# Attention of a small transformer block: queries and keys transposed once a tile and spread through memory, and the mask added by VectorE

**Profile.** How to read it: one execution, slowest core, us unless ns; L and a number is a source line. 1 busy time by engine, 2 the same in 40 slices (tenths; PEclk the granted TensorE clock), 3 DMA queues, 4 the chain that set the end, 5 groups by cost and what they waited for, 6 DMA issues and landing times.

```text
span 328.4 us, 6322 instructions
## 1 busy us (share of the span) xinstructions
PE 310.3 (94%) x1924; PEld 263.4 (80%) x1924; DVE 204.2 (62%) x549; ACT 165.5 (50%) x383; POOL 164.1 (50%) x170
## 2 busy tenths in 40 slices
PE   4999999989999999979999899999999999999995
PEld 4987556669888888868788788999998999989773
DVE  0256548889988888998988269678512232222476
ACT  0201544796766677475443674424253456554273
POOL 2001555735988778568002257777683345532351
PEclk9999999999999999999997999999999999999999
DMA  7581611112411111129523366564642366671563
GB/s 244 177 311 55 240 36 58 55 56 86 151 49 47 46 47 46 48 74 411 226 98 96 96 179 197 151 172 124 178 137 104 89 200 205 186 221 63 177 200 94
DMA packets 19959, 44.57 MB, mean 136 GB/s; under 512 B 2292, under 2 KB 12210, under 8 KB 19676
## 3 DMA queue, kind: packets, MB, share of 16 engines
q1 hardware_dynamic: 16380, 36.36, 34.0%
q0 software_dynamic: 2400, 6.56, 6.5%
q10 hardware_dynamic: 1152, 1.32, 1.3%
HBM read 37.01 MB, written 7.22 MB: 135 GB/s over the span
## 4 chain that ended last, share of the span: by engine, by line
PE 58%; SPq 16%; DMA 10%; DVE 9%; POOL 3%; issue 3%; ACT 1%; DVEq 1%; POOLq 0%; ACTq 0%
SPq L353 13%; PE banks L1674 12%; PE banks L1683 11%; PE banks L1588 11%; PE banks L1367 8%; PE banks L1412 5%; DMA vrep_sb<-v_rows 3%; PE banks L1417 3%; DVE h_sb L1355 2%; PE banks L1581 2%; DMA v_rows<-v_sb 2%; SPq L360 2%; DMA qk_sb<-y_rows 2%; PE banks L1661 2%; PE banks L1623 1%
## 5 line engine op out<-in xcount | busy, mean ns | idle before, releaser
L1674 PE MATMUL banks<-qn_sb,w_sb 128*128 128x128 f32 x400 | 49.0, 276 | 0.8 <-issue 0.8
L1674 PEld LDWEIGHTS banks<-qn_sb,w_sb 128*128 128x128 f32 x400 | 46.7, 192 | 1.3 <-issue 1.2
L1683 PE MATMUL banks<-w_sb,sq_sb 128*128 x200 | 47.1, 379 | 0.0
L531 POOL DMA_INDIRECT y_rows<-pT_sb,sidx_sb x25 | 24.8, 992 | 42.6 <-DVE pT_sb L1288 42.0
L525 POOL DMA_INDIRECT qn_sb<-z_rows,gidx_sb x25 | 26.7, 1068 | 37.4 <-DVE gidx_sb L1190 20.6
L723 ACT ACTIVATE qn_sb<-banks,col_sb 128x128 f32<-128x128 f32 x50 | 20.1, 454 | 42.2 <-PE banks L1661 42.2
L1288 DVE TENSOR_TENSOR pT_sb<-banks,p_sb 128x256 f32<-128x256 f32 x25 | 10.6, 425 | 48.3 <-PE banks L1683 42.3
L1683 PEld LDWEIGHTS banks<-w_sb,sq_sb 128*128 128x128 f32 x200 | 36.7, 190 | 4.3
L734 ACT ACTIVATE sq_sb<-banks,col_sb 128x128 f32<-128x128 f32 x100 | 31.3, 364 | 15.2 <-PE banks L1674 12.3
L1367 PE MATMUL banks<-patch_sb,wtok_sb 128*128 128x252 f32 (+1 forms) x120 | 26.1, 380 | 4.3 <-DMA wtok_sb<-in_w_tok 4.3
L1367 PEld LDWEIGHTS banks<-patch_sb,wtok_sb 128*128 128x128 f32 x120 | 22.7, 206 | 6.6 <-DMA wtok_sb<-in_w_tok 4.3
(11 more groups left out here) (251 smaller groups left out, 640.3 us busy)
## 6 DMA issues: line engine op xcount, KB each, us to landing
w_sb<-in_w SPq DMA_DIRECT2D x25, 512.0 KB
w_sb<-in_w SPq DMA_DIRECT2D x1, 4096.0 KB, 12.5
vrep_sb<-v_rows SPq DMA_DIRECT2D x33, 114.0 KB
patch_sb<-in_patches SPq DMA_DIRECT2D x3, 756.0 KB, 4.5
qk_sb<-y_rows SPq DMA_DIRECT2D x10, 224.0 KB, 5.7
v_rows<-v_sb SPq DMA_DIRECT2D x11, 114.0 KB
z_rows<-h_sb SPq DMA_DIRECT2D x11, 114.0 KB
out_rows<-h_sb SPq DMA_DIRECT2D x10, 112.0 KB
```

The lines of the kernel that those rows point to most:

```text
L531: pool.indirect_dma_start(out=y_dram, out_offset=bass.IndirectOffsetOnAxis(ap=sidx_sb[:, j:j + 1], axis=0), in_=ys_sb[:, s * D:(s + 1) * D ...
L1674: last = nc.tensor.matmul(bank[2 + 2 * s + c // 2][:, (c % 2) * 128:(c % 2 + 1) * 128], w1_sb[:, w0:w0 + 128], xsT_sb[:, (2 * s + k) * 128 ...
L1683: last = nc.tensor.matmul(bank[6 + s][:, 0:D], hidT_sb[:, s * HID + k * 128:s * HID + (k + 1) * 128], w2_sb[:, ds(e * 4 * D + k * D, D)], ...
```

**Starting point.**

| what | value |
|---|---|
| time, three runs | 328.62, 330.31, 331.7 us |
| span of the profiled execution | 328.4 us |
| PE busy | 310.3 us, 94% |
| DVE busy | 204.2 us, 62% |
| ACT busy | 165.5 us, 50% |
| POOL busy | 164.1 us, 50% |
| granted TensorE clock, 70 to 142 us | 1.00 |
| share of the 16 DMA engines, 88 to 142 us | 0.12 to 0.16 |
| SPq L353 (`load_v`) in the chain that ended last | 13% of the span |

**Computes.**

```python
q = (x @ Wq.T).reshape(N, L, H, D).transpose(0, 2, 1, 3)
k = (x @ Wk.T).reshape(N, L, H, D).transpose(0, 2, 1, 3)
v = (x @ Wv.T).reshape(N, L, H, D).transpose(0, 2, 1, 3)
q = _layernorm(q, gq, bq)
k = _layernorm(k, gk, bk)
scores = jnp.einsum('nhld,nhmd->nhlm', q, k) * SM_SCALE
scores = jnp.where(causal, scores, NEG)
attn = jax.nn.softmax(scores, axis=-1)
out = jnp.einsum('nhlm,nhmd->nhld', attn, v)
out = out.transpose(0, 2, 1, 3).reshape(N, L, EMB)
return out @ Wo.T + bo
```

**Modification.**

`qn_sb` gets q and k of a tile once, in 512 columns, by one multiplication on GpSimd, and PE transposes it in four pieces of 128 columns into one bank instead of sixteen pieces of 96 into four. ScalarE writes the result with scale and bias into a staging area in three instructions, and VectorE no longer takes part in this. SyncE stores the staging area to memory (one transfer, 256 runs of 342 elements), and loads it back in six transfers a tile, two for each image, each of 32 partitions by 8 pairs, in runs of 38 elements (queries) or 76 (keys). `qd_sb` and `kc_sb` hold three tiles instead of two, and the turning runs three tiles ahead instead of two. The mask matmul, its operands and their copies are gone; VectorE adds the mask to the scores in their bank before it takes the maximum. The loop over tiles is unrolled on each engine, and the bank of the transposed output moves.

```diff
+        qk_dram = nc.dram_tensor("qk_rows", (QRING, 2 * 128, QKW), fp32, kind="Internal").ap()
...
+            def store_qk(t):
+                if t == 0:
+                    sp.wait_ge(q_cleared, 3)
+                sp.wait_ge(stage_set, t + 1)
+                if t >= QRING:
+                    sp.wait_ge(d_qk[t % QRING], 96 * (t // QRING))
+                sp.dma_start(qk_dram[t % QRING].rearrange("(h p) c -> p h c", h=2), stage(t)).then_inc(d_stage[t % 2], 16)
+
+            def load_qk(t):
+                sp.wait_ge(d_stage[t % 2], 16 * (t // 2 + 1))
+                if t >= QRING:
+                    sp.wait_ge(scored, 2 * (t - QRING + 1))
+                s = t % QRING
+                rows = qk_dram[s].rearrange("(n r) c -> r n c", r=32)
+                for i in range(IPT):
+                    r = slice(32 * i, 32 * i + 32)
+                    qd = qd_sb[r, s * NH // 2 * T:(s + 1) * NH // 2 * T].rearrange("p (n m) -> p n m", m=T)
+                    sp.dma_start(qd[:, :, SEQ * i:SEQ * (i + 1)], rows[:, :, SEQ * i:SEQ * (i + 1)]).then_inc(d_qk[s], 16)
+                    sp.dma_start(kc_sb[r, s * CH:(s + 1) * CH].rearrange("p (n c) -> p n c", c=2 * SEQ),
+                                 rows[:, :, T + 2 * SEQ * i:T + 2 * SEQ * (i + 1)]).then_inc(d_qk[s], 16)
+
             for t in range(NT):
+                if t in (8, 9, 10):
+                    store_qk(t - 8)
                 sp.wait_ge(v_kept_cr, t + 3)
                 if t >= RING:
                     sp.wait_ge(d_v[t % RING], 16 * (t // RING))
                 sp.dma_start(v_dram[t * T:(t + 1) * T, :], v_sb[0:T, t * D:(t + 1) * D]).then_inc(d_v[t % RING], 16)
                 if 1 <= t <= RING:
                     load_v(t - 1)
+                if t in (8, 9, 10):
+                    load_qk(t - 8)
             sp.dma_start(aT_sb[:, :], gens_t).then_inc(d_gen, 16)
-            for t in range(RING, NT):
-                load_v(t)
+            for t in range(3, NT):
+                store_qk(t)
+                if t + 1 < NT:
+                    load_v(t + 1)
+                load_qk(t)
...
+            def keep_qk(t):
+                act.wait_ge(qk_turned, t + 1)
+                if t >= 2:
+                    act.wait_ge(d_stage[t % 2], 16 * (t // 2))
+                nc.scalar.activation(stage(t)[:, :, 0:T], bank[2][:, 0:2 * T].rearrange("p (h m) -> p h m", h=2), ACT.Identity,
+                                     scale=col(C_GQ), bias=col(C_BQ))
+                src = bank[2][:, 2 * T:4 * T].rearrange("p (h i m) -> p h i m", h=2, i=IPT)
+                dst = stage(t)[:, :, T:QKW].rearrange("p h (i a m) -> p h i a m", i=IPT, a=2)
+                for a in range(2):
+                    last = nc.scalar.activation(dst[:, :, :, a, :], src, ACT.Identity, scale=col(C_GK + a), bias=col(C_BK + a))
+                last.then_inc(stage_set, 1)
...
                     dve.wait_ge(scored, 2 * t + hf + 1)
+                    nc.vector.tensor_tensor(sc, sc, mask8, ALU.add).then_inc(max_set, 1)
+                    dve.wait_ge(max_set, 4 * t + 2 * hf + 1)
                     nc.vector.tensor_reduce(mx, sc, AX.X, ALU.max).then_inc(max_set, 1)
...
+            def turn_qk(t):
+                pe.wait_ge(qkn_set, t + 1)
                 if behind(t, 1):
+                    pe.wait_ge(stage_set, t)
+                for n in range(4):
+                    at = t % 2 * 2 * D + n * 128
+                    last = nc.tensor.transpose(bank[2][:, n * T:(n + 1) * T], qn_sb[0:T, at:at + 128], identT)
+                last.then_inc(qk_turned, 1)
+
+            def scores(t):
+                pe.wait_ge(d_qk[t % QRING], 96 * (t // QRING + 1))
                 for hf in range(2):
                     pe.wait_ge(shifted_cr, 2 * t + hf + 1)
-                    nc.tensor.matmul(bank[4 + hf][0:T, 0:CH // 2], idb_sb[0:T, :], mask8, start=True, stop=False, skip_group_check=True)
                     for n in range(4):
-                        q0, k0 = (s * NH // 2 + 4 * hf + n) * T, s * CH + (4 * hf + n) * 2 * SEQ
+                        q0, k0 = (t % QRING * NH // 2 + 4 * hf + n) * T, t % QRING * CH + (4 * hf + n) * 2 * SEQ
                         last = nc.tensor.matmul(bank[4 + hf][0:T, n * 2 * SEQ:(n + 1) * 2 * SEQ], qd_sb[0:96, q0:q0 + T],
-                                                kc_sb[0:96, k0:k0 + 2 * SEQ], start=False, stop=True, skip_group_check=True)
+                                                kc_sb[0:96, k0:k0 + 2 * SEQ], start=True, stop=True, skip_group_check=True)
                     last.then_inc(scored, 1)
```

More of the change, by code:

```diff
@@ L28 @@
 CH = NH * SEQ
-RW = NH * IPT
 RING = 4
+QRING = 3
+QKW = 3 * T
 E, HID = 8, 512
@@ L86, in early_sb @@
                 return early.enter_context(nc.sbuf_tensor(name, [128, width], dt))
-            qd_sb = early_sb("qd_sb", 2 * NH // 2 * T, fp32)
-            kc_sb = early_sb("kc_sb", 2 * CH, fp32)
+            qd_sb = early_sb("qd_sb", QRING * NH // 2 * T, fp32)
+            kc_sb = early_sb("kc_sb", QRING * CH, fp32)
             vrep_sb = early_sb("vrep_sb", RING * IPT * D, fp32)
@@ L97, in vit_kernel @@
         con_sb = sb("con_sb", NCONST)
-        idb_sb = sb("idb_sb", T, bf16)
-        maskb_sb = sb("maskb_sb", SEQ, bf16)
         h_sb = sb("h_sb", NT * D)
@@ L107, in vit_kernel @@
         qn_sb = sb("qn_sb", 2 * IPT * D)
-        kn_sb = sb("kn_sb", 2 * IPT * D)
+        kn_sb = sb("kn_sb", 2 * 512)
         p_sb = sb("p_sb", E * D + G * 512)
@@ L150, in vit_kernel @@
         a_sb, aT_sb = patch_sb[:, 0:G * 512], wqkv_sb
+        stage_sb = patch_sb[:, G * 512:G * 512 + 4 * QKW]
         tmp_sb = p_sb[:, 2 * CH:2 * CH + 2 * IPT * D]
@@ L199, in vit_kernel @@
         d_out = sem("d_out")
-        consts_set, half_set = sem("consts_set"), sem("half_set")
+        half_set = sem("half_set")
         dve_chain, pool_chain = sem("dve_chain"), sem("pool_chain")
@@ L208, in vit_kernel @@
             sem("qk_made"), sem("v_made"), sem("qk_squared_cr"), sem("v_kept_cr"), sem("ss_set_cr"))
-        rs_set, qn_set, kn_set, q_turned, k_turned = sem("rs_set"), sem("qn_set"), sem("kn_set"), sem("q_turned"), sem("k_turned")
-        q_kept, ka_kept, kv_kept, v_spread = sem("q_kept"), sem("ka_kept"), sem("kv_kept"), sem("v_spread")
+        rs_set, qkn_set, qk_turned = sem("rs_set"), sem("qkn_set"), sem("qk_turned")
+        stage_set, v_spread = sem("stage_set"), sem("v_spread")
+        d_stage = [sem("d_stage0"), sem("d_stage1")]
+        d_qk = [sem(f"d_qk{n}") for n in range(QRING)]
         scored, shifted_cr, max_set, probs_set = sem("scored"), sem("shifted_cr"), sem("max_set"), sem("probs_set")
@@ L278, in parts, with attn_tiles, stage, att_bank @@
             return [(2, T)] + ([(0, 2)] if lead else [])
[L280 to L287, removed]
-                step(t, t % 2)
[L290 to L302, removed]
+        def attn_tiles(step):
+            for t in range(NT):
+                step(t, t % 2)
+        def stage(t):
+            return stage_sb[:, t % 2 * 2 * QKW:(t % 2 + 1) * 2 * QKW].rearrange("p (h c) -> p h c", h=2)
+        def att_bank(t):
+            return bank[2][:, 0:2 * T] if t >= NT - 2 else bank[1][:, 256:256 + 2 * T]
         def ahead(t, n):
-            return not isinstance(t, int) or t + n < NT
+            return t + n < NT
         def behind(t, n):
-            return not isinstance(t, int) or t >= n
+            return t >= n
         EARLY = 4
@@ L446, in norm @@
                 if t >= 2:
[L447 to L455, removed]
+                    pool.wait_ge(qk_turned, t - 1)
+                pool.tensor_tensor(qn_sb[0:T, t % 2 * 2 * D:(t % 2 + 1) * 2 * D].rearrange("p (g d) -> p g d", d=HD),
+                                   qk_sb[0:T, t * 2 * D:(t + 1) * 2 * D].rearrange("p (g d) -> p g d", d=HD),
+                                   rs_sb[0:T, t * 2 * NH:(t + 1) * 2 * NH].unsqueeze(2).broadcast_to([T, 2 * NH, HD]),
+                                   ALU.mult).then_inc(qkn_set, 1)
             def spread(t):
@@ L483, in refine @@
                 link(pool.tensor_scalar(u, u, -0.5, 1.5, ALU.mult, ALU.add))
-                rs = rs_sb[0:T, IPT * a:IPT * b].rearrange("p (n i c) -> p n i c", i=IPT, c=2)
-                r, u = [x.rearrange("p (n c) -> p n c", c=2).unsqueeze(2).broadcast_to([T, (b - a) // 2, IPT, 2]) for x in (r, u)]
-                pool.tensor_tensor(rs, r, u, ALU.mult).then_inc(rs_set, 1)
+                pool.tensor_tensor(rs_sb[0:T, a:b], r, u, ALU.mult).then_inc(rs_set, 1)
                 pool.wait_ge(rs_set, 2)
@@ L492, in _ @@
             norm(2)
-            norm_k(2)
+            spread(1)
             norm(3)
-            spread(1)
-            norm_k(3)
             refine()
+            norm(4)
             def powers(n, a, b):
@@ L508, in _ @@
                     gather_images(t - 1)
-                if 1 <= t < NT - 3:
-                    norm(t + 3)
-                    norm_k(t + 3)
+                if 1 <= t < NT - 4:
```

(151 more changed lines are left out.)

**Outcome.** New time over old: 1.1453, so slower.

The changed kernel takes 378.0 us (median of 4 runs, 376.24 to 378.93) against 329.54 us before (328.62 to 331.7): a ratio of 1.1453, 95% interval [1.1397, 1.1509]. The profiled execution took 376.24 us, with a span of 374.4 us against 328.4 us: 46.0 us more.

The account below looks back on a forecast made before the run. The prediction took attention as bound equally by its engines and SyncE's queue, at about 7.1 us a tile. Seven more transfers a tile and a later start add 35 to 65 us, taken as 50: 330 + 50 = 380 us, range 352 to 408.

Parts of the forecast that it names:

- the sum for the queue: SyncE's queue in attention: the last load ends 35 to 65 us later than the last value load before; 50 us taken.
- Bound as much by SyncE's queue: Attention before the change: the queue issues 21 value loads in 49.69 us, 7.1 us a tile, the engines' pitch too.
- The queue's own work, which adds rather than hides: SyncE's queue: seven more transfers a tile, 0.41 to 0.82 us each, add up; pitch from 7.1 to 10 to 13 us.
- The start: Tile 0's store waits behind tile 7's stored values, near 78 us; landings there took 6.14 us.
- The engines' gain: VectorE loses 2.3 us of key copies, gains 0.9 us of mask additions: about 1.4 us a tile, some 15 us.
- The way to the other side: If 2.37 us is busy engines draining, new transfers slip in beside value loads: about 325 us; chance 0.04 (faster over 1%).

**Why the prediction came near, and which of its steps failed.**

The prediction was 380 us, with 352 to 408 us as its range; measured are 378.0 us. The direction, the size and the place (SyncE's queue) were right. So was the sum for the queue: SyncE issued the last load of attention by 182.9 us instead of 134.05 us, 48.8 us later, where the prediction had taken 50 us out of 35 to 65 us. But the terms inside it were not those that were measured. Value loads and unhindered issues were cheaper than it reckoned, back-pressure took the room that they left, and that the two came to the same pitch is luck.

- **Main cause.** The queries and keys now pass through the same queue as the loads of the values, which are crowded onto a few DMA engines, and everything issued behind those loads waits for them. This is shown by spreading the value loads alone, with the same bytes and more issues: the changed kernel fell from 378.0 to 334.13 us, only 1.1% over the kernel before. The first store left the queue at 57.70 us instead of 77.00 us, the first scores came at 67.5 us instead of 88.4 us, and a tile took 7.6 us instead of 10.6 us. SyncE's wait for the stores to land hardly moved (22.4 us in all instead of 23.1 us), so it isn't that wait which cost the time.
- **How few engines.** With only value loads in flight (the run without later transfers of queries and keys), and a queue that issued them without a pause, the DMA share was 0.14 of 16 engines, as much as 2.2 engines that never rest. The Trainium skill, "DMA: Bandwidth & Descriptors", section "Why a DMA increments its semaphore by 16 and not by 1", says that a transfer runs on the largest number of engines up to 16 that divides the slowest dimension of both sides. By that rule 38 partitions give 2 engines and 32 give 16. The traces agree: the share is that of 2.2 engines, and with the loads of the kernel before cut into 32 and 6 partitions the share from 50 to 60 us rose from 0.18 to 0.53 and the median issue of a value load fell from 2.38 to 0.32 us. Which engines carried them no trace here shows.
- **"Bound as much by SyncE's queue" failed.** The prediction took the value loads (21 issues in 49.69 us, 7.1 us a tile) as an equal bound of the kernel before, and a landing of 10.58 us as that of the last of them. The load of that landing had been issued by 123.90 us; the last was issued only at 131.2 us. With the value loads spread, the kernel before took 329.4 us, a ratio of 0.9967 [0.9937, 0.9998], and PE's tiles stayed 7.25 us apart, though all value loads had been issued 18 us earlier. The engines set the pitch; the queue just kept up with them. It was near its own limit, though: with faster engines and no other transfers it issued 21 value loads in 46.73 us, 6.7 us a tile.
- **"The queue's own work, which adds rather than hides" failed in its parts.** The prediction added seven issues of 0.41 to 0.82 us to value loads that stay at 2.37 us each. Unhindered, an issue with 256 runs took 0.45 us and a store 0.40 us, some 3.2 us a tile, near the low end of 2.9 to 5.7 us. The three value issues fell from 7.1 to about 2.2 to 4.1 us a tile and hid while the store landed (4.2 to 6 us). What filled the tile up to 10.6 us was back-pressure: behind the value loads the six issues took 5.7 us instead of 2.8 us. The sum of 10 to 13 us a tile held the measured 10.6 us all the same, by luck in its parts.
- **The start was under-sized.** The prediction put it down to one landing of 6.14 us after a store near 78 us, and by these figures the first scores would come 16 us or more after 68 us; yet its sum grew only from 32 to 63 us to 35 to 65 us for it. The first scores came 20.7 us later (88.4 instead of 67.7 us). ScalarE stages tile 2's queries and keys into the buffer that tile 0's store must first have left, and stood 21.3 us in that wait, ahead of its share of the last product of queries and keys. The store's data were ready near 58 us, but the queue came to it at 77 us. With that store moved ahead of the value loads of tile 3, and the next two stores and the first loads put where they then fit, the wait fell to 11.8 us and the time to 372.91 us. With the value loads spread it fell to 0.75 us.
- **The engines' gain was there, and hardly used.** Foreseen were 1.4 us a tile, from VectorE's rows. With the later transfers of queries and keys left out (the scores are then not those of the tiles), PE's tiles came every 5.34 us instead of 7.25 us, 1.9 us less, and the time was 344.37 us in spite of the late start. PE was then busy for 10.00 of 10 us, so it is PE that sets this pace. VectorE's mask cost nothing: with the mask back on PE the kernel took 379.82 us.
- **The way to the other side was half right.** The prediction saw that the 2.37 us might be a few engines draining, and concluded that new transfers would then slip in beside them. The runs bear out the first half. But the new transfers did not slip in: in the changed kernel a load of keys landed in 2.8 us (median), with the value loads spread in 2.2 us, and its six issues took 5.7 us instead of 2.8 us. That they share engines with the value loads explains both, but no run separates the shared engines from the shared queue. That reading makes the time longer, not shorter.
- **What stays open.** The run with the transfers one tile later in the queue took 387.71 us, because tile 3's loads came behind three more value loads and PE ran nothing from 110 to 120 us. So no run takes the store's round trip out by itself; it is still in the kernel with spread value loads. That kernel took 1.011 of the kernel before, and the kernel before with the same spread loads 0.9967, so the change still costs about 1.4% once both have them, and that rest was not traced to its cause. Nor was the order of the queue tried with spread loads.

**What to carry to other kernels.**

Before new transfers go into a queue, look at what is already in it: a transfer whose issue takes several times as long as one of similar size (here 2.37 us for 114 rows against 0.41 us for 128) was backed up here, and what was put behind it was held up too. Choose the partitions of a transfer so that it spreads; 32 and 6 in place of 38 was worth 43.9 us here once something urgent stood behind it, and at most 0.6% when nothing did. A queue's large share of the chain that ended last (13% of the span in the kernel before) does not show that it sets the pitch: see whether the engines' distance from tile to tile moves when the queue is relieved.

**What the runs showed of the hardware that was not expected.**

In all runs that start late, the stretch in which PE has nothing to do is followed by a lower TensorE clock, for a longer or a shorter time. In the changed kernel PE ran nothing from about 65 to 86 us, and its granted clock was 0.50 (1.2 GHz of 2.4) from 70 us on, and stayed there although PE was then busy for 9.65 and 9.04 of 10 us. Windows of the changed kernel (PE's and the other engines' busy us and counts, then PE's clock, DMA share, GB/s):

```profile
70.00:80.00 10.00, 0.00 (x0) 0.00 (x0) 0.00 (x0) 0.00 (x0) 0.00 (x0) 0.50 0.31 105
...
100.00:110.00 10.00, 9.65 (x44) 8.46 (x43) 3.81 (x11) 2.90 (x7) 2.83 (x4) 0.50 0.60 164
110.00:120.00 10.00, 9.04 (x41) 7.88 (x40) 4.27 (x11) 3.25 (x8) 4.97 (x5) 0.50 0.38 100
```

The run with the mask back on PE stood still just as long (0.50 from 70 to 100 us), was busy for 7.83 of the 10 us before 100 us, and then had 0.93:

```profile
100.00:110.00 10.00, 8.93 (x65) 7.33 (x63) 3.84 (x13) 4.71 (x12) 3.90 (x4) 0.93 0.58 159
```

It took 379.82 us all the same, no less than the 378.0 us of the changed kernel, so the longer stretch at the lower clock is not where that one's time went.

With the value loads spread, the two levels can be read from one run. PE's timeline there, the products of values of four tiles:

```profile
81.23 3.31 PE L1449 MATMUL banks<-vd_sb,pT_sb 114*114 114x147 f32 x12 [0.35 <-ACT pT_sb L638]
90.02 3.31 PE L1449 MATMUL banks<-vd_sb,pT_sb 114*114 114x147 f32 x12 [0.35 <-ACT pT_sb L638]
...
105.40 1.75 PE L1449 MATMUL banks<-vd_sb,pT_sb 114*114 114x147 f32 x12
110.74 1.75 PE L1449 MATMUL banks<-vd_sb,pT_sb 114*114 114x147 f32 x12
```

At the lower level the twelve matmuls take 3.31 us and the tiles are 8.8 us apart; at the upper level it is 1.75 us and 5.34 us. The clock did not set the pitch of the changed kernel either: its stores were as far apart late, at 145 to 166 us (10.4 and 10.7 us, at a granted clock of 0.74 to 0.89), as on the mean (10.6 us). In the kernel with spread value loads the stores of the first two steady tiles were 9.3 us apart (80.04 to 89.34 us) and the next 7.1 us, so the lower clock cost it some 2 us there, by estimate from these figures. No run shows what that comes to in its whole time.
